# Two staging buffers for the weight loads of a Mamba block's opening stage, and another order of the weight loads in its last stage

## The diff under test

In stage A, w_in is loaded in sixteen pieces of 128 x 2048 instead of eight of 128 x 4096, alternating between two staging tiles of half the width, so the memory for them is the same. w_xp alternates between two small tiles. w_dt and a_log keep using one. In stage C, the list named for two tiles holds the same tile twice, and every load uses index 0: there is one staging tile as before; w_we and w_wg are loaded first, then w_out, then w_fg.

```diff
-            wstage = es.enter_context(nc.sbuf_tensor("wstage", [128, 4096], F32))
-            vstage = es.enter_context(nc.sbuf_tensor("vstage", [128, 96], F32))
+            wstg = [es.enter_context(nc.sbuf_tensor(f"wstage{i}", [128, 2048],
+                                                    F32)) for i in range(2)]
+            wstage = wstg[0]
+            vstg = [es.enter_context(nc.sbuf_tensor(f"vstage{i}", [128, 96],
+                                                    F32)) for i in range(2)]
+            vstage = vstg[0]
...
-            for kc in range(8):
-                df.dma([(wstage[:, :], w_in[kc * 128:(kc + 1) * 128, :])],
-                       writes=[("wstage",)])
-                df.step("dve", lambda e, kc=kc: e.tensor_copy(
-                    warena[:, kc * 4096:(kc + 1) * 4096], wstage[:, :]),
-                    reads=[("wstage",)],
-                    writes=[("wa", 4 * kc + j) for j in range(4)])
+            for hr in range(16):
+                kc, h = divmod(hr, 2)
+                wp = hr % 2
+                df.dma([(wstg[wp][:, :],
+                         w_in[kc * 128:(kc + 1) * 128,
+                              h * 2048:(h + 1) * 2048])],
+                       writes=[("wstage", wp)])
+                df.step("dve", lambda e, kc=kc, h=h, wp=wp: e.tensor_copy(
+                    warena[:, kc * 4096 + h * 2048:kc * 4096 + (h + 1) * 2048],
+                    wstg[wp][:, :]),
+                    reads=[("wstage", wp)],
+                    writes=[("wa", 4 * kc + 2 * h + j) for j in range(2)])
             for dc in range(NDC):
-                df.dma([(vstage[:, 0:96], w_xp[dc * 128:(dc + 1) * 128, :])],
-                       writes=[("vstage",)])
-                df.step("dve", lambda e, dc=dc: e.tensor_copy(
-                    wxp[:, dc * 96:(dc + 1) * 96], vstage[:, 0:96]),
-                    reads=[("vstage",)], writes=[("wxp", dc)])
+                vp = dc % 2
+                df.dma([(vstg[vp][:, 0:96], w_xp[dc * 128:(dc + 1) * 128, :])],
+                       writes=[("vstage", vp)])
+                df.step("dve", lambda e, dc=dc, vp=vp: e.tensor_copy(
+                    wxp[:, dc * 96:(dc + 1) * 96], vstg[vp][:, 0:96]),
+                    reads=[("vstage", vp)], writes=[("wxp", dc)])
...
-            wstage = sbC("wstage2", [128, 1032])
-            for dc in range(NDC):
-                df.dma([(wstage[:, 0:1024], w_out[dc * 128:(dc + 1) * 128, :])],
-                       writes=[("wstage2",)])
...
+            wstgC = [sbC("wstage2_0", [128, 1032])]
+            wstgC.append(wstgC[0])
             for kc in range(NMC):
...
+                wp = 0
+                df.dma([(wstgC[wp][:, 0:1024], w_we[kc * 128:(kc + 1) * 128, :]),
+                        (wstgC[wp][:, 1024:1032],
+                         w_wg[kc * 128:(kc + 1) * 128, :])],
+                       writes=[("wstage2", wp)])
...
+            for dc in range(NDC):
+                wp = 0
+                df.dma([(wstgC[wp][:, 0:1024], w_out[dc * 128:(dc + 1) * 128, :])],
+                       writes=[("wstage2", wp)])
...
+            for kc in range(NMC):
+                wp = 0
+                df.dma([(wstgC[wp][:, 0:1024], w_fg[kc * 128:(kc + 1) * 128, :])],
+                       writes=[("wstage2", wp)])
```

More of the change, by code:

```diff
@@ L283, in build_nc @@
                    reads=[("idh",)], writes=[("identd",)])
-            for kc in range(8):
-                df.dma([(wstage[:, :], w_in[kc * 128:(kc + 1) * 128, :])],
-                       writes=[("wstage",)])
-                df.step("dve", lambda e, kc=kc: e.tensor_copy(
-                    warena[:, kc * 4096:(kc + 1) * 4096], wstage[:, :]),
-                    reads=[("wstage",)],
-                    writes=[("wa", 4 * kc + j) for j in range(4)])
-            for dc in range(NDC):
-                df.dma([(vstage[:, 0:96], w_xp[dc * 128:(dc + 1) * 128, :])],
-                       writes=[("vstage",)])
-                df.step("dve", lambda e, dc=dc: e.tensor_copy(
-                    wxp[:, dc * 96:(dc + 1) * 96], vstage[:, 0:96]),
-                    reads=[("vstage",)], writes=[("wxp", dc)])
-            df.dma([(wstage[0:64, 0:DI], w_dt)], writes=[("wstage",)])
+            for hr in range(16):
[10 more added lines that the diff above has]
+                    writes=[("wa", 4 * kc + 2 * h + j) for j in range(2)])
+            for dc in range(NDC):
+                vp = dc % 2
[4 more added lines that the diff above has]
+                    reads=[("vstage", vp)], writes=[("wxp", dc)])
+            df.dma([(wstage[0:64, 0:DI], w_dt)], writes=[("wstage", 0)])
             df.step("dve", lambda e: e.tensor_copy(wdt[:, :], wstage[0:64, 0:DI]),
-                    reads=[("wstage",)], writes=[("wdt",)])
+                    reads=[("wstage", 0)], writes=[("wdt",)])
             for dc in range(NDC):
@@ L306, in build_nc @@
                         (dcol[:, dc:dc + 1], d_vec[dc * 128:(dc + 1) * 128].unsqueeze(1))],
-                       writes=[("vstage",), ("cvecs", dc)])
+                       writes=[("vstage", 0), ("cvecs", dc)])
                 df.step("act", lambda e, dc=dc: e.activation(
                     out=acol[:, dc * 16:(dc + 1) * 16], in_=vstage[:, 0:16],
-                    func=AF.Exp), reads=[("vstage",)], writes=[("acole", dc)])
+                    func=AF.Exp), reads=[("vstage", 0)], writes=[("acole", dc)])
                 df.step("dve", lambda e, dc=dc: e.tensor_scalar_mul(
@@ L677, in build_nc @@
             psB = es.enter_context(nc.psum_tensor("psB", [128, CS], F32))
-            wstage = sbC("wstage2", [128, 1032])
-            for dc in range(NDC):
-                df.dma([(wstage[:, 0:1024], w_out[dc * 128:(dc + 1) * 128, :])],
-                       writes=[("wstage2",)])
-                df.step("dve", lambda e, dc=dc: e.tensor_copy(
-                    warena[:, dc * 1024:(dc + 1) * 1024], wstage[:, 0:1024]),
-                    reads=[("wstage2",)], writes=[("wa", dc)])
-            for kc in range(NMC):
[L686 to L700, removed]
@@ new lines, in build_nc, with cpw @@
+            wstgC = [sbC("wstage2_0", [128, 1032])]
+            wstgC.append(wstgC[0])
+            for kc in range(NMC):
+                wp = 0
[3 more added lines that the diff above has]
+                       writes=[("wstage2", wp)])
+                def cpw(e, kc=kc, wp=wp):
+                    e.tensor_copy(warena[:, 24576 + kc * 1024:
+                                         24576 + (kc + 1) * 1024],
+                                  wstgC[wp][:, 0:1024])
+                    e.tensor_copy(w_wg_ap(kc), wstgC[wp][:, 1024:1032])
+                df.step("dve", cpw, reads=[("wstage2", wp)],
@@ L701, in build_nc @@
                         writes=[("wa", 24 + kc), ("wa", 32)],
                         serial=False)
+            for dc in range(NDC):
+                wp = 0
+                df.dma([(wstgC[wp][:, 0:1024], w_out[dc * 128:(dc + 1) * 128, :])],
+                       writes=[("wstage2", wp)])
+                df.step("dve", lambda e, dc=dc, wp=wp: e.tensor_copy(
+                    warena[:, dc * 1024:(dc + 1) * 1024], wstgC[wp][:, 0:1024]),
+                    reads=[("wstage2", wp)], writes=[("wa", dc)])
@@ L703, in build_nc @@
+            for kc in range(NMC):
+                wp = 0
+                df.dma([(wstgC[wp][:, 0:1024], w_fg[kc * 128:(kc + 1) * 128, :])],
+                       writes=[("wstage2", wp)])
+                df.step("dve", lambda e, kc=kc, wp=wp: e.tensor_copy(
+                    warena[:, 16384 + kc * 1024:16384 + (kc + 1) * 1024],
+                    wstgC[wp][:, 0:1024]),
+                    reads=[("wstage2", wp)], writes=[("wa", 16 + kc)])
             df.step("dve", lambda e: (e.tensor_copy(identf[:, :], ident[:, :]),
```

## The computation

```python
# x: (16, 2048, 1024); d_inner = 2048, d_state = 16, dt_rank = 64
xi, z = split(x @ in_proj_w)                      # 1024 -> 2 x 2048
xi = silu(causal_conv4(xi) + conv_b)
dt, Bm, Cm = split(xi @ x_proj_w)                 # 2048 -> 64 + 16 + 16
dt = softplus(dt @ dt_proj_w + dt_proj_b)
h[t] = exp(dt[t] * A) * h[t-1] + dt[t] * xi[t] * Bm[t];  y[t] = h[t] . Cm[t] + xi[t] * D
new = (y * silu(z)) @ out_proj_w                  # 2048 -> 1024
fg = sigmoid(x @ fg_w + fg_b)
x = layernorm(x + fg * x + (1 - fg) * new)
logits = x @ Wg + bg                              # 1024 -> 8
x = layernorm(x + (x @ We + be) * max(softmax(logits)))
```

## Where the time went without the edit

| | |
|---|---|
| time, median of 2 runs | 6844.07 us (6843.34 to 6844.79) |
| profiled execution | 6855.15 us, span 6853.6 us (core 6; the cores' spans 6819.7 to 6853.6 us) |
| busy in the span | DVE 4802.6 us (70%), PE 2195.9 us (32%), ACT 1720.4 us (25%) |
| chain that ended last | DVE 62%, PE 16%, DMA 8%, issue 6%, SPq 5%, ACT 3% |
| first matmul of stage A | 219.99 us |
| first weight load of stage C | 5681.82 us |
| idle of VectorE before the casts from `wstage` | w_in 74.4 us in 8, w_out 65.9 us in 16, w_wg (issued with w_we) 36.3 us in 8, w_fg 33.7 us in 8 |

### One profiled run, no edit

The page is one execution under the profiler, slowest core; times in us unless marked ns, Lnnn a source line. Parts: engine busy times, 40 slices in busy tenths (PEclk is TensorE's granted clock), DMA queues, the critical chain, the costliest instruction groups (busy, mean ns, idle before and its releaser), DMA issues.

```text
span 6853.6 us, 25979 instructions; the slowest of 8 cores (6819.7 to 6853.6 us)
## 1 busy us (share of the span) xinstructions
PE 2195.9 (32%) x7044; PEld 754.9 (11%) x7184; DVE 4802.6 (70%) x2828; ACT 1720.4 (25%) x1830; POOL 0.2 (0%) x4
## 2 busy tenths in 40 slices
PE   0577721222221122222022222202222220687885
PEld 0233310000000000000000000000000000222221
DVE  1455527888883888888388888838898892356565
ACT  0233313232320323232123232312323230122121
POOL 0000000000000000000000000000000000000000
PEclk9999965555555555555555555555555555788787
DMA  3222241000005000000300000060000002212110
GB/s 107 62 74 74 62 69 21 9 14 9 14 9 49 18 9 14 12 11 11 57 9 14 9 14 9 11 57 9 14 9 14 9 11 94 80 37 74 38 49 25
DMA packets 143821, 221.66 MB, mean 32 GB/s; under 512 B 23776, under 2 KB 72928, under 8 KB 142560
## 3 DMA queue, kind: packets, MB, share of 16 engines
q1 hardware_dynamic: 143680, 220.01, 13.3%
HBM read 152.57 MB, written 67.40 MB: 32 GB/s over the span
## 4 chain that ended last, share of the span: by engine, by line
DVE 62%; PE 16%; DMA 8%; issue 6%; SPq 5%; ACT 3%; DVEq 1%; ACTq 0%
DVE hbg L76 33%; DVE prodg L76 8%; DVE dubg L76 8%; PE psN L76 5%; SPq L76 5%; DVE cacc L76 4%; DMA zsb<-z_hbm 3%; PE psY L76 3%; PE psA L76 3%; PE psS L76 2%; ACT dabg L76 1%; PE psF L76 1%; DVE y L76 1%; DVE xln L76 1%; ACT tmpb L76 1%
## 5 line engine op out<-in xcount | busy, mean ns | idle before, releaser
L76 DVE TENSOR_TENSOR_SCAN hbg<-dabg,dubg 128x4100 bf16<-128x4100 f32 x256 | 2227.1, 8700 | 26.7 <-DVE dubg L76 0.5
L76 PE MATMUL psY<-prodg,ident 128*128 128x512 bf16 x2005 | 891.1, 622 | 3790.2 <-DVE dubg L76 3125.9
L76 ACT ACTIVATE dabg<-dt,acol 128x1024 f32<-128x1024 f32 x1024 | 1084.8, 1136 | 1108.6 <-DVE hstate L76 561.3
L76 PEld LDWEIGHTS psY<-prodg,ident 128*128 128x128 bf16 x2048 | 264.4, 138 | 4412.1 <-issue 4412.1
L76 PE MATMUL psA<-xb,warena 128*128 128x512 bf16 x2006 | 479.0, 392 | 420.0 <-DVE xb L76 243.1
L76 DVE TENSOR_TENSOR prodg<-hbg,warena 128x4096 bf16<-128x4096 bf16 x256 | 587.0, 2293 | 36.6 <-DVE hstate L76 12.3
L76 DVE TENSOR_TENSOR dubg<-dub,warena 128x4096 bf16<-128x4096 bf16 x256 | 587.0, 2293 | 27.3 <-DVE dubg L76 0.9
L76 ACT ACTIVATE rawb<-psD,dtbc 128x1024 f32<-128x1024 f32 x64 | 71.2, 1113 | 1806.8 <-PE psD L76 1800.9
L76 DVE TENSOR_TENSOR dub<-dt,usb 128x1024 bf16<-128x1024 f32 x64 | 78.4, 1225 | 425.6 <-DMA zsb<-z_hbm 419.9
L76 PE MATMUL psN<-ybufc,warena 128*128 128x512 bf16 x1005 | 272.7, 432 | 224.6 <-DVE xbC L76 219.7
L76 DVE SCALAR_TENSOR_TENSOR cacc<-xi_pad,cw,cacc 128x512 bf16<-128x512 bf16 x384 | 288.5, 751 | 40.7 <-DVE cacc L76 0.9
(11 more groups left out here) (75 smaller groups left out, 1782.4 us busy)
## 6 DMA issues: line engine op xcount, KB each, us to landing
warena<-xdblb_hbm SPq DMA_DIRECT2D x16, 2048.0 KB, 68.7
wstage<-w_in SPq DMA_DIRECT2D x8, 2048.0 KB, 8.3
xs<-x_fm SPq DMA_DIRECT2D x8, 2048.0 KB, 13.6
u_hbm<-ub SPq DMA_DIRECT2D x32, 512.0 KB, 5.1
z_hbm<-z_all SPq DMA_DIRECT2D x32, 512.0 KB, 5.7
usb<-u_hbm SPq DMA_DIRECT2D x64, 256.0 KB, 2.9
zsb<-z_hbm SPq DMA_DIRECT2D x64, 256.0 KB, 3.3
y_hbm<-ybf SPq DMA_DIRECT2D x64, 256.0 KB, 2.0
```

The source lines that it names most:

```text
L76: ins = real(*a, **kw)
```

## Forecast, written ahead of the run

The prediction took the opening stage to be bound by one serial chain of DMA, cast, DMA, with TensorE starting at 220 us. 28 + 17 = 45 us off 6844 us gave 6799 us, range 6783 to 6822 us.

## On the chip

Run time went down by 0.69%.

The changed kernel takes 6809.28 us (median of 38 runs, 6790.31 to 6946.18); the kernel before, in 37 runs, 6854.74 us (6835.73 to 6976.36). The ratio is 0.9931, 95% interval [0.9912, 0.995]: 47 us less (0.0069 x 6855), between 34 and 60 us by the interval. Executions in which one die took over 1% longer than the other at a lower granted clock are left out of every ratio here, but not out of the medians. The profiled execution took a span of 6799.1 us.

A forecast was written before the change was run, and what follows sets the result against it.

The forecast's parts named there:

- The forecast's two terms: Opening stage: 28 us from w_in and 17 us from w_xp, 45 us in all, off the end one for one.
- w_in, 28 us predicted: Opening stage, w_in loads: period per 2048 KB falls from 10.50 to about 7.0 us, eight times, giving back 28 us.
- the best throughput in a slice: Opening stage, w_in: the DMA row's best slice moved 314 GB/s, which gives 6.7 us per 2048 KB.
- the casts to be hidden behind the other buffer's load: Opening stage, w_in: casts of 2.3 us hidden by the second buffer, period about 7.0 us per 2048 KB.
- w_xp, 17 us predicted: Opening stage, w_xp loads: two in flight halve 2.15 us per slice, sixteen times 1.07, 17 us.
- The vectors, the biases and the first load of x: Opening stage after w_xp: a_log chain, bias loads and first load of x stay as they are, only start earlier.
- Nothing from the last stage: Last stage: only the order changes, 32 slices through one buffer at the same period, y and x queue behind; no gain.
- The way to a slower kernel: Opening stage: two loads only share throughput; w_in grows 14 us, w_xp gains nothing, about 6858 us; no own chance given.

## Afterwards

### Why the prediction was right, and where its terms were off

The prediction was 6799 us, 45 us less than the 6844 us that two runs had given for the kernel before. The changed kernel took 6809.28 us, in the range of 6783 to 6822 us; the kernel before took 6854.74 us in 37 runs, which is why the absolute time lies 10 us above the forecast while the saving does not. By the measured ratio the kernel saves 47 us, between 34 and 60. Taking from all executions only the dies whose cores all had a granted clock of at least 0.636, the mean span fell by 42.3 us (6829.7 to 6787.4 us, standard errors 1.1 and 0.9). The forecast's two terms were together 3 us too large, so that 45 lies nearer to 47 than to 42 is no merit of theirs.

**The main cause.** Each core's program is serial until its weights are in: the first matmul cannot start before. That first matmul came 42.0 us earlier (219.2 to 177.2 us on the mean of the cores), because a second staging buffer let the next piece of w_in and w_xp travel while the last one was landing or being cast. The same 42 us came off the end. With the staging buffers of the opening stage alone the ratio was 0.9914 [0.9883, 0.9946] and the first matmul at 177.3 us; with the new load order of the last stage alone it was 0.9992 [0.9962, 1.0022].

**w_in, 28 us predicted, 25.5 measured.** The mechanism held, the size was off by a tenth. The prediction took the period per 2048 KB from the best throughput in a slice (314 GB/s, 6.7 us) and held the casts to be hidden behind the other buffer's load, 7.0 us in all. That slice, 210 to 220 us, is the one in which the first load of x was landing, not w_in; in finer slices w_in itself reached 437 GB/s before, so 314 was no ceiling, and that 6.7 us came out near the result was luck. The period measured 7.47 us. It is the round trip of one buffer: a piece of 1024 KB landed in 5.9 us at the median with two in flight, its cast took 1.24 us, and two hand-overs some 0.2 us, about 7.4 us, and each buffer goes round once per 2048 KB. The cast thus stays in the period, at half its length (1.24 of 2.31 us). The round trip is what the trace adds up to; whether a third buffer would shorten the period is not shown. The DMA engines were busy for 0.87 of the time (0.54 before), so at most 13% could be had from it. The Trainium skill, page "HBM Reference", section "Specifications (TRN2)", gives a core about 358 GB/s as its share when both cores of a pair stream. The 269 GB/s on the mean here lie under it, the best 1.5 us slice, 426 GB/s, above it.

**w_xp, 17 us predicted, 16.1 measured.** Two small loads in flight made a period of 2.25 us into one of 1.18 us, on the mean of the cores. With w_xp put back to one buffer its casts took 33.6 us again (33.8 before, 17.7 with two), and the first matmul came at 192.7 us. The vectors, the biases and the first load of x behind them took what they had taken (92.8 us before, 92.4 after).

**Nothing from the last stage.** This held: only one staging tile exists there, its 32 loads are 4.7 us apart on the mean before and 4.8 us after, and the first load of x queues behind them all (from the first weight load to the first cast of x 167.0 us before, 165.7 after, 166.5 with the order changed alone).

**The way to a slower kernel** was that two loads in flight only share what one had, so that half loads pay the fixed cost twice. With half loads through one buffer this cost is real: w_in was through 19.3 us later than before (14 us were estimated), and the kernel's ratio was 1.0016 [0.9985, 1.0047] although w_xp still had its gain. But with two buffers a piece landed in 5.9 us instead of 5.2 alone, so the other load cost it 0.7 us, and the two loops ran side by side: 6.65 us per piece became about 3.7. The Trainium skill, page "SBUF — State Buffer", section "The DMA setup-cost knee", puts a transfer at about 2 us plus its bytes at 436 GB/s, which for 1024 KB is an estimate of 4.4 us. A piece alone took 5.2 us here with all eight cores loading, and the 48 KB loads about 1.8 us, so the trace agrees on the fixed part roughly and has the large piece slower.

**Why it is only 0.7%.** The 42 us cut ahead of the first matmul are 0.6% of 6850 us, and everything behind it, 6.6 ms, is unchanged. The two profiles differ by 12.6 us more behind the first matmul than the prelude explains. The kernel with the old prelude and the new order alone had the shortest rest of all (6599.6 us against 6606.4 with the whole change and 6619.0 before), and over all executions the dies at a granted clock of at least 0.636 gained 42.3 us in all, so these 12.6 us are spread among executions. What sets that spread, 13 us between single executions in the scan stage alone (4615.5 to 4628.6 us), stays open.

### What to carry to other kernels

Double buffering is priced by the round trip of one buffer: time to landing with the other load in flight, plus the cast, plus the hand-overs, divided by the number of buffers. Here that is 7.47 us for two pieces where the best throughput had promised 6.7 to 7.0, and a split into smaller pieces without the second buffer is a loss (13.3 us against 10.5 per 2048 KB). A cut in a serial prelude that nothing overlaps comes off the end in full (42.0 us at the first matmul, 42.3 at the end), however small its share of the profile. Another order of loads through one and the same buffer buys nothing (ratio 0.9992). And where the time of the slowest core is too vague, the mean span of the dies at a like granted clock, over many executions, can still show an effect of 0.6%.

### What the runs showed of the hardware that was not expected

A second 1024 KB load in flight delayed a load by only 0.5 to 0.7 us of 5.2 in the median of each of the eight cores, which all load at once, although its bytes are the same again and the two overlap for most of their time. In the steady part (20 to 60 us, slowest core of each kernel) one load in flight moved 157 GB/s with the DMA engines busy for 0.44 of the time, two moved 285 GB/s at 0.89.

The loads of w_in at the start of the program are slower than the later ones. Of the two that are issued 0.5 us apart in the changed kernel, the second took 10.06 us to landing (later ones 5.4 to 6.8 in the chain). Alone in flight, the first 1024 KB took 6.98 us on one core and 5.66 on another against 5.2 later, and the first 2048 KB 10.55 us against 8.0. Why was not tried; it is outside of what the change moves.
